# Sparse mixture of experts through sorted rows, and inverses in eight unrolled slots

## The diff under test

- Each token is written twice to DRAM, once for each chosen expert, in rows of 258 words (token number, gate, 256 features), sorted by expert. The place of a row is counted on TensorE and VectorE, and GpSimd issues one indirect transfer for each tile of 128 tokens and each rank: 128, and 16 more that fill the ends of the experts' regions.
- In the two factor stretches 72 tiles each of sorted rows are loaded, transposed, multiplied by the one expert of the tile (plain float32, its column offset read from a table into a register), weighted, and sent back to the token's place by 72 indirect transfers. The dense products of all eight experts are gone.
- Stage one runs unrolled; its projection is one plain float32 product instead of three passes, and the normalisation moves from GpSimd and VectorE to ScalarE.
- The inverses run unrolled in eight slots of one PSUM bank each, in an order that a small list scheduler fixes at build time. Their iteration counts depend on the chunk, chunk 0 has none, and the slots start without a stop of all engines after stage one. Half problems start in each slot when its two chunks are done.
- The output stage loads two arrays of expert results instead of one, and GpSimd adds both to x.

```diff
+def turns_of(plans, starts, cost, takers, needs):
+    at = [0] * len(plans)
+    ready = list(starts)
+    left = [sum(cost(job) + sum(time for engine, time in takers(job)) for job in plan) for plan in plans]
+    free = {"PE": 0.0, "DVE": 0.0, "ACT": 0.0}
+    evicted, turns = {}, []
+    def begin(s):
+        job = plans[s][at[s]]
+        if any(key not in evicted for key in needs(s, job)):
+            return None
+        return max([free["PE"], ready[s]] + [evicted[key] for key in needs(s, job)])
+    while any(at[s] < len(plan) for s, plan in enumerate(plans)):
+        could = [(begin(s), -left[s], s) for s, plan in enumerate(plans) if at[s] < len(plan) and begin(s) is not None]
+        time, _, s = min(could)
+        job = plans[s][at[s]]
+        turns.append((s,) + job[:3])
+        at[s] += 1
+        left[s] -= cost(job) + sum(time for engine, time in takers(job))
+        free["PE"] = time + cost(job)
+        ready[s] = free["PE"]
+        for engine, time in takers(job):
+            free[engine] = max(free[engine], ready[s] + 0.3) + time
+            ready[s] = free[engine]
+        evicted[(s,) + job[:3]] = ready[s]
+    return turns
...
+    CLASSES = (1, 6, K - 1)
+    grades = [newton_scales(1.0 + P * k) for k in CLASSES]
...
+    NS = 8
+    HALVES = 2
+    def chunk_of(s, n):
+        return (s + 1, s + NS)[n] if s < NS - 1 else (0, K - 1)[n]
...
+    def plan_of(s):
+        plan = []
+        for n in range(3):
+            for it in range(nit_of(s, n)):
+                kind = "low" if it < low_of(s, n) - 1 else "both" if it == low_of(s, n) - 1 else "whole"
+                plan += [(n, "T", it, kind), (n, "X", it, "last" if it == nit_of(s, n) - 1 else kind)]
+            if n == HALVES:
+                plan += [(n, "F", 0, "")] + [(n, "V", part, "") for part in range(4)]
+            else:
+                plan += [(n, "AU", 0, ""), (n, "G", 0, ""), (n, "TR", 0, "")]
+        return plan
...
+                bank = [ps(f"bank{i}", [P, B, P]) for i in range(8)]
+                pA = [bank[i] for i in (0, 1, 4, 5, 6, 2, 3, 7)]
...
+            def send(q, t):
+                k = q * QK + t // B
+                pool.wait_ge(xn_ready, k + 1)
+                if k >= 2 * QK and t % B == 0:
+                    pool.wait_ge(rows_out[k % (2 * QK)], SENT)
+                for r in range(RANKS):
+                    gp.indirect_dma_start(rows[r], bass.IndirectOffsetOnAxis(ap=place[:, q, r, t:t + 1], axis=0),
+                                         ring[q % 3][:, t, columns(r)], None).then_inc(rows_out[k % (2 * QK)], 16)
...
+            def send_back(n):
+                r, slot = n // PAIRS, n % SLOTS
+                for t in range(2):
+                    pool.wait_ge(ys_ready, 2 * n + t + 1)
+                    gp.indirect_dma_start(
+                        ys[r], bass.IndirectOffsetOnAxis(ap=xs[slot][:, t, id_of(r)].bitcast(I32), axis=0),
+                        xs[slot][:, t, x_of(r)], None).then_inc(ys_sent[slot], 16)
...
+            for n in range(RANKS * PAIRS):
+                r, slot = n // PAIRS, n % SLOTS
+                if n >= SLOTS:
+                    sp.wait_ge(ys_sent[slot], n // SLOTS * 32)
+                for t in range(2):
+                    j = 2 * (n % PAIRS) + t
+                    at = sp.value_load(table[j:j + 1, r:r + 1], min_val=0, max_val=E * CAP + (SPARE - 1) * P)
+                    sp.dma_start(xs[slot][:, t], rows[r][bass.ds(at, P), :]).then_inc(xs_loaded[slot], 16)
...
+            def keep_xs(n):
+                act.wait_ge(xsT_full, n + 1)
+                if n >= 2:
+                    act.wait_ge(ys_full, n - 1)
+                copy(xsT[n % 2][:], pXs[n % 2]).then_inc(xsT_kept, 1)
+            def weigh(n):
+                r, slot = n // PAIRS, n % SLOTS
+                act.wait_ge(ys_full, n + 1)
+                for t in range(2):
+                    copy(xs[slot][:, t, x_of(r)], pYs[n % 2][:, t], xs[slot][:, t, gate_of(r)]).then_inc(ys_ready, 1)
...
-                def beside(c, h, but):
-                    m = M1 + j * MJ + c // SLOT
-                    at = c % SLOT
-                    expert(m, m % 2, at // 2, 2 * (at % 2), h, m // 2, but)
-                    if h == 1 and at == 1 and m + 1 < 2 * K:
-                        xm_low(m + 1, (m + 1) % 2, True)
...
-            def three(o, hi_t, lo_t, w_hi, w_lo):
-                for c in range(DC):
-                    mm(o, hi_t(c), w_hi(c), start=(c == 0), stop=False)
-                    mm(o, hi_t(c), w_lo(c), start=False, stop=False)
-                for c in range(DC):
-                    ins = mm(o, lo_t(c), w_hi(c), start=False, stop=(c == DC - 1))
-                return ins
...
+            def project_qkv(g):
+                for t in range(B):
+                    pe.wait_ge(xT_kept, g * 2 + t // 2 + 1)
+                    if g * B + t >= 2:
+                        pe.wait_ge(qkv_ready, g * B + (t - 1))
+                    for c in range(DC):
+                        ins = mm(qb[t % 2][:, 0:NQ], qx[g % 2][:, t, c], wq[:, c], start=(c == 0), stop=(c == DC - 1))
+                    ins.then_inc(qb_full[t % 2], 1)
...
+            def count(q):
+                pe.wait_ge(chosen_ready, q + 1)
+                if q:
+                    pe.wait_ge(taken_ready, q)
+                mm(psC[:], before_me[:], chosen[:, :, quarter(q)], start=True, stop=False)
+                mm(psC[:], ones[:], taken16[:].unsqueeze(2).broadcast_to([P, RANKS, QT_TILES, E]), start=False, stop=False)
+                for n in range(1, QT_TILES):
+                    ins = mm(psC[:, :, n:QT_TILES], ones[:],
+                             chosen[:, :, q * QT_TILES:(q + 1) * QT_TILES - n], start=False, stop=(n == QT_TILES - 1))
+                ins.then_inc(count_full, 1)
...
+            def xs_transpose(n):
+                r, slot = n // PAIRS, n % SLOTS
+                pe.wait_ge(xs_loaded[slot], 32 * (n // SLOTS + 1))
+                if n >= 2:
+                    pe.wait_ge(xsT_kept, n - 1)
+                at = x_of(r).start
                 for t in range(2):
                     for c in range(DC):
-                        ins = tr(bank[:, 2 * t + c], xm[par][:, t, c * P:(c + 1) * P], ident[:])
-                ins.then_inc(xmT_full, 1)
-            def experts(m, par, t, q):
-                if t == 0 and q == 0:
-                    pe.wait_ge(xm_lo, m + 1)
-                if t or not (isinstance(m, int) and m == 0):
-                    pe.wait_ge(mb_used[q], m * 2 + t)
-                three(mb[q][:].rearrange("p h n -> p (h n)"),
-                      lambda c: xh[par][:, c, t], lambda c: xl[par][:, c, t],
-                      lambda c: we_hi[:, c, q * 512:(q + 1) * 512],
-                      lambda c: we_lo[:, c, q * 512:(q + 1) * 512]).then_inc(mb_full[q], 1)
                 for t in range(2):
+                    j = 2 * (n % PAIRS) + t
+                    at = pe.value_load(table[j:j + 1, RANKS + r:RANKS + r + 1], min_val=0, max_val=(E - 1) * D)
                     for c in range(DC):
-                        ins = tr(bank[:, 2 * t + c], xbuf[par][:, 2 * h + t, c * P:(c + 1) * P], ident[:])
-                ins.then_inc(xT_full, 1)
-            def project_qkv(g):
-                pe.wait_ge(xT_lo, g * 2 + 2)
-                for t in range(B):
-                    if t >= 2 or not (isinstance(g, int) and g == 0):
-                        pe.wait_ge(qkv_ready, g * B + (t - 1))
-                    three(qb[t % 2][:, 0:NQ], lambda c: qh[:, c, t], lambda c: ql[:, c, t],
-                          lambda c: wq_hi[:, c], lambda c: wq_lo[:, c]).then_inc(qb_full[t % 2], 1)
+                        ins = mm(pYs[n % 2][:, t], xsT[n % 2][:, t, c], we_sb[:, c, bass.ds(at, D)],
+                                 start=(c == 0), stop=(c == DC - 1))
+                ins.then_inc(ys_full, 1)
...
+                st.done(gp.tensor_tensor(yin[0][par][:], yin[0][par][:], yin[1][par][:], ALU.add))
+                st.wait()
+                gp.tensor_tensor(xin[par][:], xin[par][:], yin[0][par][:], ALU.add).then_inc(in_summed, 1)
...
+            for i, (s, n, step, it) in enumerate(turns):
+                nit, low = nit_of(s, n), low_of(s, n)
+                k = chunk_of(s, n) if n < HALVES else None
+                both = it == low - 1
+                if step == "T":
+                    if it == 0:
+                        wait_to_start(s, n)
+                    else:
+                        pe.wait_ge(by_act, act_at.at[s, n, "E", it - 1])
+                    if both:
+                        pe.wait_ge(by_pool, pool_at.at[s, n, "L", 0])
+                    if it >= low and n == HALVES:
+                        pe.wait_ge(by_act, act_at.at[s, n, "S", 0])
+                    for b in range(B):
+                        if it < low:
+                            ins = mm(pA[s][:, b], Sr[s][:, b], Xr[s][:, b], start=True, stop=not both)
+                            if both:
```

(128 more changed lines are left out.)

1633 lines of the change are left out of this document (794 added, 839 removed).

## The program it belongs to

```python
Q, K, V = xn @ Wq.T + bq, xn @ Wk.T + bk, xn @ Wv.T + bv
def step(carry, qkv):            # scan over the 2048 tokens, A0 = I, M0 = 0
    A, M = carry
    q, k, v = qkv
    s_t = sum(k * q)
    u = k / (norm(k) + 1e-6)
    Au = A @ u
    denom = 1 + u @ Au
    A = A - outer(Au, Au) / denom
    M = M + outer(v, s_t * Au / denom)
    return (A, M), M @ q
attn = O @ Wo.T + bo

gate = softmax(xn @ Wg + bg)     # 8 experts
topk_vals, topk_idx = top_k(gate, 2)
gate_sparse = scattered topk_vals, divided by their sum
ffn = sum over experts e of gate_sparse[e] * (xn @ We[e].T + be[e])
out = x + attn + ffn
```

## The kernel as it stood

| | us |
|---|---|
| device time, median | 1104.1 |
| span of the profiled execution | 1103.2 |
| PE busy | 971.1 (88%) |
| PEld busy | 828.4 (75%) |
| DVE busy | 764.2 (69%) |
| ACT busy | 433.0 (39%) |
| POOL busy | 492.9 (45%) |
| DMA moved | 62.33 MB, 56 GB/s |

### One profiled run, no edit

The page is one execution under the profiler, slowest core; times in us unless marked ns, Lnnn a source line. Parts: engine busy times, 40 slices in busy tenths (PEclk is TensorE's granted clock), DMA queues, the critical chain, the costliest instruction groups (busy, mean ns, idle before and its releaser), DMA issues. The chain is left out here.

```text
span 1103.2 us, 19349 instructions
## 1 busy us (share of the span) xinstructions
PE 971.1 (88%) x6434; PEld 828.4 (75%) x6434; DVE 764.2 (69%) x1639; ACT 433.0 (39%) x934; POOL 492.9 (45%) x538
## 2 busy tenths in 40 slices
PE   3788788888888888999999999999899899969997
PEld 3677677777777767898787665778689767859997
DVE  6888877888788768867967520799623499764444
ACT  3344333444444345646645420223322123333332
POOL 5255444444445453231344002498533298644443
PEclk9899988899899998999999965899989799989999
DMA  5211111112110010000000000011100011036786
GB/s 174 77 49 48 48 48 57 57 48 67 57 48 29 29 49 11 1 0 0 0 0 2 1 1 1 29 39 39 48 0 0 11 40 39 29 123 203 265 265 229
DMA packets 52811, 62.33 MB, mean 56 GB/s; under 512 B 2732, under 2 KB 44312, under 8 KB 52504
## 3 DMA queue, kind: packets, MB, share of 16 engines
q1 hardware_dynamic: 52760, 61.67, 17.1%
HBM read 40.69 MB, written 20.97 MB: 56 GB/s over the span
## 5 line engine op out<-in xcount | busy, mean ns | idle before, releaser
L1412 PE MATMUL mb<-we_hi,xh 128*128 128x512 f32 x512 | 213.7, 417 | 4.1 <-DVE acc L1023 3.5
L1413 PE MATMUL mb<-we_lo,xh 128*128 128x512 f32 x512 | 202.9, 396 | 0.0
L514 POOL TENSOR_TENSOR tmp<-tmp 128x512 f32<-128x512 f32 x64 | 88.2, 1378 | 199.3 <-ACT tmp L738 199.3
L738 ACT ACTIVATE tmp<-mb,gates 128x256 f32<-128x256 f32 x256 | 107.4, 473 | 149.9 <-PE mb L1415 149.9
L1415 PE MATMUL mb<-we_hi,xl 128*128 128x512 f32 x512 | 159.4, 393 | 0.0
L1412 PEld LDWEIGHTS mb<-we_hi,xh 128*128 128x128 f32 x512 | 99.1, 194 | 29.5 <-DVE acc L1023 11.2
L1415 PEld LDWEIGHTS mb<-we_hi,xl 128*128 128x128 f32 x512 | 96.7, 189 | 21.7
L1413 PEld LDWEIGHTS mb<-we_lo,xh 128*128 128x128 f32 x512 | 98.6, 193 | 17.1
L1412 PE MATMUL qb<-wq_hi,qh 128*128 128x392 f32 x128 | 54.8, 428 | 53.1 <-DVE qkv L1049 52.0
L1023 DVE SCALAR_TENSOR_TENSOR acc<-mb,gates,acc 128x256 f32<-128x256 f32 x192 | 90.3, 477 | 10.6 <-PE mb L1415 7.8
L1203 DVE SCALAR_TENSOR_TENSOR Vr<-pT,twoI 128x512 f16<-128x512 f32 x136 | 87.3, 686 | 9.2 <-PE pT L1556 4.5
(11 more groups left out here) (222 smaller groups left out, 2279.8 us busy)
## 6 DMA issues: line engine op xcount, KB each, us to landing
xbuf<-in_x SPq DMA_DIRECT2D x16, 512.0 KB, 4.0
xm<-in_x SPq DMA_DIRECT2D x32, 256.0 KB, 2.7
part_dram<-acc SPq DMA_DIRECT2D x32, 256.0 KB, 2.0
xin<-in_x SPq DMA_DIRECT2D x16, 512.0 KB, 4.9
pin<-part_dram SPq DMA_DIRECT2D x16, 512.0 KB, 5.6
out<-obuf SPq DMA_DIRECT2D x16, 512.0 KB, 3.4
v_dram<-qkv SPq DMA_DIRECT2D x16, 256.0 KB, 2.6
vin<-v_dram SPq DMA_DIRECT2D x16, 256.0 KB, 5.0
```

Source lines behind the costliest of these rows:

```text
L514: st.done(nc.gpsimd.tensor_tensor(four[:, 0], four[:, 0], four[:, 1], ALU.add))
L738: return nc.scalar.activation(o, i, ACT.Copy, scale=scale)
L1412: mm(o, hi_t(c), w_hi(c), start=(c == 0), stop=False)
L1413: mm(o, hi_t(c), w_lo(c), start=False, stop=False)
```

## Measured

New time over old: 0.779, so faster.

The kernel after takes 852.6 us in the median of four runs (851.0 to 853.6); the kernel before took 1104.0 us beside it (1087.1 to 1104.4). The ratio is 0.779, with a 95% interval of 0.770 to 0.788. In some executions of the kernel before TensorE's clock stays up in the last products of the inverses, and those end near 1086 us (1087.1 here, 234 us above the kernel after): they make the interval wide and lift the ratio above 852.6/1104.0 = 0.772.

The account below looks back on a forecast made before the run. The prediction took TensorE to be near full in every stage but the panel one. Its terms summed as 1104 - 207 - 65 + 7 = 839 us, with a little less idle 832 us, range 760 to 905.

Parts of the forecast that it names:

- The 7 us of less idle time between the stages: Between stages: a little less idle time takes the sum of 839 us to the forecast 832 us.
- Stage one: forecast 205 us long: Stage one: without its half of the dense expert products and with a plain projection, ends near 205 us, not 412: -207.
- The three-pass projection becomes one plain product: Stage one: one plain float32 product replaces three passes; 392 columns take about 0.62 us, a chunk's eight 5 us.
- 9 to 10 us of TensorE and 11.5 us a chunk: Stage one: TensorE needs 9 to 10 us a chunk, VectorE and ScalarE about as long; chunk taken at 11.5 us.
- The inverses: forecast -65: Inverses: about a tenth fewer iterations and waits filled by the halves bring 270 us to about 205.
- the fill of the waits: Inverses: work of the halves fills the waits, part of the fall from 270 to about 205 us.
- The factor stretches: forecast 0: Factor stretches: each stays near 109 us, with row tiles at 94 us of TensorE and 72 scatters at 108 us.
- The output stage: forecast +7: Output stage: two expert arrays loaded, DMA share from 0.70 to near 0.9, a second GpSimd addition per chunk: +7 us.
- The way to slower: GpSimd's 304 scatters: at over 3 us each, factor stretches grow over 210 us, inverses wait, about 1130 us; slower 0.05.

## Afterwards

### Why the prediction was right in its sum and wrong in its steps

The measured 852.6 us lies 20.6 us above the forecast 832 and inside its range; faster was forecast and came. Two of the five terms were far off and cancelled, which was luck: stage one gave 47 us more than was said, the inverses 57 us less. The 7 us of less idle time between the stages did not show.

- **Stage one: forecast 205 us long, measured 160.** The gain was off by 47 us, and the step behind it failed. It read TensorE's 321 busy of 380 us as near full and gave the gain to the experts' matmuls and the passes of the projection that leave. In the old stage one VectorE's queue was the first limit: GpSimd normalised x with 128x1024 passes of 1.9 us, and VectorE's 128x32 passes beside them lasted until those were through, 1.8 and 1.6 us instead of 0.19; two more, beside GpSimd's additions of the expert sums, took 1.2 and 0.55 us. TensorE waited 52 us in all for an eviction that stands behind them, and after such a gap its matmuls ran at a lower clock for some microseconds (0.53 us instead of 0.34). With the normalisation moved to ScalarE in the old kernel and nothing else changed, stage one ended 74 us earlier, at 344 us: 50 us of TensorE's waits, and 25 us of matmul time as the clock rose from 0.92 to 0.99. With five sixths of its expert matmuls taken away (and most of their evictions and sums) but the normalisation on GpSimd, it ended only 70 us earlier, where those matmuls had taken 165.
- **The main cause of the measured outcome is the new stage one, which ends 252 to 254 us earlier; no single part of it gives that.** Step by step: 74 us for the normalisation on ScalarE; 43 more for five sixths of the experts' products with the plain projection; 72 for the second buffer of the projected chunk with the order that it allows (with one buffer the new kernel took 923.1 us and ended stage one at 238 us); the remaining 63 us were not taken apart. The effects depend on one another, as each limit showed only once the one ahead of it was gone.
- **"The three-pass projection becomes one plain product" as part of the gain: missed.** In the old kernel that change alone moved the end of stage one from 417.7 to 416.8 us. At the higher clock the plain product is the dearer one on TensorE, 1.38 us a tile and 1.08 us for the three passes; what it takes away is VectorE's splitting, 19.4 us, which did not shorten the stage either while the stretched passes were there. In the new stage one, where TensorE sets the pace, a projection matmul matters: computed twice it cost 75 us.
- **9 to 10 us of TensorE and 11.5 us a chunk in the new stage one: both too long.** A chunk takes 9.2 us, of which TensorE works 8.4 (117 us for 14 chunks). The projection's part was put at 5 us from the 0.353 us of a panel product, which is one of two overlapping records of it; it measured 5.5 us a chunk (77 us for 14 chunks). VectorE and ScalarE run beside TensorE, 101 and 92 of 127 us busy, and do not add to it.
- **The inverses: forecast -65, measured -8.** TensorE's work fell as was meant, from 250 us to 204, with 7% fewer matmuls (2464 to 2294; a tenth of the iterations was said). What failed is that the fill of the waits took no account of GpSimd's queue. 80 scatters at 1.27 us are 101 us of it, and the float16 copies and low parts that TensorE waits for stand among and behind them: 38.6 us of waits, one of them of 33 us. With that staging on VectorE the stretch took 227 us and the kernel 819.8 us; the other 22 us to the forecast 205 stay, 12 of them waits for VectorE's evictions. The cost of a scatter had been counted in the factor stretches only. Even the 8 us are no gain of the new order: in the profiled execution of the kernel before the last 160 matmuls of the inverses ran at 0.53 of the clock. Where they ran at 1.00 (the kernel before with the plain projection, whose inverses are the same) the stretch takes 252 us with 234 us of TensorE's work, so at like clock the new inverses are 9 us longer.
- **The factor stretches: forecast 0, measured within 1 us.** Right in size, by another limit than the one priced highest. A scatter was put at 1.5 us, 108 us for 72. It takes mostly 1.27 us; in a factor stretch 67 of them took 72 us and 16 us of issue, so 72 are about 94 us, and GpSimd waited 17 and 27 us for results that it was to send. TensorE, busy for 100 of 110 us, is the fuller of the two (the row tiles were put at 94 us and took 90); VectorE, put near 75 us, is busy for 55 and 61. No run took them apart.
- **The output stage: forecast +7, measured +7.3.** The second array of expert results raises the DMA share from 0.70 to 0.89, as was said. The load of x stands behind both arrays, and GpSimd waits for it. But from the first to the last product on the tile pW the stage grew by only 1.5 us (106.1 to 107.6); the other 5.8 us lie behind the last one (19.3 to 25.1), where the last chunk's x takes 5.8 us to land. No run took this apart.
- **The way to slower, over 3 us a scatter, did not come:** 1.27 us. There are 288 scatters (128 and 16 out, 144 back), not the 304 that were counted.

The wait of GpSimd in the output stage of the kernel after, and the last load of x in the chain of work that ended last:

```profile
L940 POOL TENSOR_TENSOR yin<-yin 128x1024 f32<-128x1024 f32 x16 | 37.9, 2370 | 23.5 <-DMA xin<-in_x 23.5
```

```profile
834.59 5.78 DMA xin<-in_x
```

### What to carry to other kernels

A busy share near 0.85 on TensorE doesn't show that TensorE sets the pace: here it hid a VectorE queue that waited for GpSimd, and taking away five sixths of the expert matmuls moved the end of stage one by 70 us, moving one normalisation by 74. Ask what ends TensorE's idle time: nearly all of it (52 of 59 us) was one eviction. Look for small VectorE passes whose time differs by a factor of ten between calls, and lay their ends beside GpSimd's. When indirect transfers move onto GpSimd, count the whole of its queue and move off it whatever another engine waits for.

### What the runs showed of the hardware

- In the chunk shown, each VectorE pass with two SBUF inputs that started beside a running GpSimd pass ended within 0.06 us of it: 1.81 us for a pass of 128x32, 0.19 us alone. Passes with one SBUF input (the reductions) between them kept 0.19 us.
- A scatter of 128 rows of 1032 bytes takes GpSimd 0.96 us and 0.30 us of issue. The 144 that send results of 1024 bytes a row back to their tokens take 0.97 us in the median and 1.06 in the mean. The data of the 128 that sort the tokens land 2.4 to 5.3 us after the issue.
- The granted clock can take back part of what the work saved: with fewer matmuls in stage one it fell from 0.92 to 0.79, a mean of stretches at the two levels of 1.2 and 2.4 GHz.
- The last 160 matmuls of the inverses took 42.5 us at 0.53 in one execution and 24.3 us at 1.00 in another. In both the engine had been at 0.98 until 640 us; what made the two differ, these runs don't show.
- At the higher clock the three passes over high and low parts of one tile's projection (256 features by 392 columns) take TensorE 1.08 us, the plain float32 product 1.38 us (recorded as two overlapping matmuls of 0.49 us for each 128 features).
